# Six staging buffers for the first weights, split weight tiles shifted by one, and attention's first loads ahead of its constants

**Trace summary.** How to read it: one execution, slowest core, us unless ns; L and a number is a source line. 1 busy time by engine, 2 the same in 40 slices (tenths; PEclk the granted TensorE clock), 3 DMA queues, 4 the chain that set the end, 5 groups by cost and what they waited for, 6 DMA issues and landing times. The chain is left out here.

```text
span 3258.8 us, 56816 instructions
## 1 busy us (share of the span) xinstructions
PE 3111.4 (95%) x18944; PEld 2570.3 (79%) x18944; DVE 2010.9 (62%) x3788; ACT 1094.2 (34%) x1697; POOL 1408.8 (43%) x700
## 2 busy tenths in 40 slices
PE   5999999997999999999699999999997999999997
PEld 4888888886898899887477777777776888888886
DVE  4555655553344344434577777777755888888887
ACT  3332222221222222221377777777761000000000
POOL 2655555552223222322377777777762222222221
PEclk9999999998999999999799999999998999999998
DMA  5776656668334333433666666666675211112120
GB/s 198 261 256 234 237 215 242 236 226 329 101 126 135 116 116 129 135 103 103 154 166 165 170 169 169 169 170 169 166 227 210 72 65 71 64 64 71 58 73 36
DMA packets 271110, 503.12 MB, mean 154 GB/s; under 512 B 85072, under 2 KB 151248, under 8 KB 270800
## 3 DMA queue, kind: packets, MB, share of 16 engines
q1 hardware_dynamic: 194704, 433.72, 42.9%
q10 hardware_dynamic: 71744, 51.92, 4.9%
q0 software_dynamic: 4608, 16.78, 1.3%
HBM read 325.53 MB, written 176.55 MB: 154 GB/s over the span
## 5 line engine op out<-in xcount | busy, mean ns | idle before, releaser
L968 POOL TENSOR_TENSOR at_w_lo<-at_w_full,at_w_hi 128x1152 f16<-128x1152 f32 x256 | 610.8, 2386 | 280.6 <-ACT at_w_hi L953 279.0
L949 ACT ACTIVATE at_w_full<-at_ps_s 128x512 f32<-128x512 f32 (+3 forms) x768 | 364.9, 486 | 248.5 <-PE at_ps_s L1028 165.8
L1050 PE MATMUL at_ps_o<-at_v_parts,at_w_hi 128*128 128x195 bf16 x2304 | 409.3, 248 | 0.0
L1048 PE MATMUL at_ps_o<-at_v_parts,at_w_lo 128*128 128x130 bf16 x2304 | 391.2, 223 | 1.4 <-POOL at_w_lo L968 1.4
L998 PE MATMUL at_ps_m<-at_k_twice,at_q_split 128*128 128x512 f32 (+2 forms) x768 | 332.4, 435 | 36.4 <-DMA at_k_twice<-k_hi_d 22.3
L1096 DVE CUSTOM_DVE_ANT_0 at_masked<-at_ps_m,at_mask_q 128x384 bf16<-128x384 f32 (+3 forms) x512 | 267.6, 523 | 130.6 <-PE at_ps_m L998 93.7
L1443 DVE SCALAR_TENSOR_TENSOR ff_vx<-ff_h_x,ff_w 128x1024 bf16<-128x1024 f32 x256 | 315.3, 1232 | 4.5
L953 ACT ACTIVATE at_w_hi<-at_w_full 128x1152 f16<-128x1152 f32 x256 | 298.1, 1164 | 8.1
L70 PE MATMUL pr_ps_q<-pr_xt_hi,fr_w_hi 128*128 128x256 f32 x960 | 272.6, 284 | 12.6 <-POOL pr_xt_lo L475 10.1
L1021 PE MATMUL at_ps_s<-at_q_shift,at_k_rest 128*128 128x512 f32 (+2 forms) x768 | 264.9, 345 | 5.9 <-DMA at_k_rest<-k_lo_d 5.9
L71 PE MATMUL pr_ps_q<-pr_xt_lo,fr_w_hi 128*128 128x256 f32 x960 | 270.1, 281 | 0.0
(11 more groups left out here) (158 smaller groups left out, 7625.2 us busy)
## 6 DMA issues: line engine op xcount, KB each, us to landing
fr_xt_raw<-in_x_t SPq DMA_DIRECT2D x64, 512.0 KB, 5.2
at_k_twice<-k_hi_d SPq DMA_DIRECT2D x128, 256.0 KB, 5.5
v_parts_d<-kv_cv_parts SPq DMA_DIRECT2D x32, 780.0 KB, 6.6
at_v_parts<-v_parts_d SPq DMA_DIRECT2D x64, 390.0 KB, 3.3
kv_w_raw<-in_ctx_t SPq DMA_DIRECT2D x32, 512.0 KB, 6.7
kv_w_raw<-in_ctx_v SPq DMA_DIRECT2D x32, 512.0 KB, 6.9
k_hi_d<-kv_ck_hi SPq DMA_DIRECT2D x32, 512.0 KB, 2.6
k_lo_d<-kv_ck_lo SPq DMA_DIRECT2D x32, 512.0 KB, 3.0
```

What stands on the lines that cost most here:

```text
L949: act.activation(w_full[:, p, at + start:at + last], ps_s[slot % 2][:, start - first:last - first], ACT.Exp, scale=DH ** -0.5).then_inc(w_ ...
L968: pool.tensor_tensor(w_lo[:, p, :], w_full[:, p, :], w_hi[:, p, :], ALU.subtract).then_inc(w_lo_ready, 1)
L1048: pe.matmul(o_tile(i, VLESS), w_lo[:, p, at:at + P], v_parts[:, u, j, 0:VLESS], start=opens, stop=False, skip_group_check=True)
L1050: mm = pe.matmul(o_tile(i, VCOLS), w_hi[:, p, at:at + P], v_parts[:, u, j, :], start=False, stop=j == min(i, TPB // 2), skip_group_check=True)
```

**Starting point.**

| what | before |
|---|---|
| time, median of 3 (lowest to highest) | 3256.39 us (3255.75 to 3265.4) |
| the profiled execution's own time | 3260.53 us |
| its span in the profile | 3258.8 us |
| TensorE busy | 3111.4 us (95%) |
| VectorE busy | 2010.9 us (62%) |
| ScalarE busy | 1094.2 us (34%) |
| GpSimd busy | 1408.8 us (43%) |
| busiest of 40 slices for the DMA (733 to 815 us) | 329 GB/s |
| TensorE's wait for the second query block's low part | 6.0 us |

**Reference program.**

```python
QKV = jnp.einsum('bsd,ed->bse', X, W_in) + b_in
Q, K, V = jnp.split(QKV, 3, axis=-1)
Q, K = rope(Q, D // 2), rope(K, D // 2)
A = jnp.sum(feature_map(K) * V, axis=-2)          # feature_map: x / max(norm(x), 1e-12)
Y = jnp.einsum('bsd,ed->bse', A[:, None, :] * Q, W_out) + b_out
attn = Y + X
x = _layernorm(x + attn)
x = _layernorm(x + causal_softmax_attention(x, ctx, ctx))
h = jax.nn.relu(x @ W1 + b1)
alpha = jax.nn.softmax(h @ W2 + b2, axis=-1)
x = _layernorm(x + sum_k(alpha[..., k] * (U[k] @ (V[k] @ x))))
```

**Change tried.** The weights of keys and values are staged in six buffers, four of them tiles that are idle so early, and the bias is loaded by SyncE after the ninth piece. The split weight row blocks go ahead of the context by one step: block 0 is done before the first context tile, block t + 1 with tile t, and none with the last tile; the store of the last context rows is cut in two. In the attention stage the first loads no longer wait for the constants, two fills move from VectorE to GpSimd, and a semaphore of their own releases the load of the shift row.

```diff
--- before.py
+++ after.py
         ps_o = c.ps("pr_ps_o", [P, D])
         ps_t = c.ps("pr_ps_t", [P, C, P])
 
-        w_loaded = [c.sem(f"kv_w_loaded{i}") for i in range(2)]
+        staged = [w_raw[:, 0, :], w_raw[:, 1, :], k_rows[:, :], v_rows[:, :],
+                  rot[:, :, :].rearrange("p f d -> p (f d)"), acc[:, :]]
+        STAGED = len(staged)
+        w_loaded = [c.sem(f"kv_w_loaded{i}") for i in range(STAGED)]
         w_hi_ready, w_lo_ready = c.sem("kv_w_hi_ready"), c.sem("kv_w_lo_ready")
         bias_loaded, ones_ready = c.sem("kv_bias_loaded"), c.sem("kv_ones_ready")
...
                         return v_t[bass.ds((n - 3 * C) * 2 * P, 2 * P), :].rearrange("(c p) r -> p c r", p=P)
                     return u_t[bass.ds((n - 3 * C - KR // P) * P, P), :]
 
-                def begin(t, kind):
-                    sp.wait_ge(ck_lo_ready, t * 2 + 1)
+                def load_context(t):
+                    sp.wait_ge(ck_lo_ready, t * 2 + 2)
                     sp.dma_start(ck_raw, ctx_t[bass.ds(t * P, P), :]).then_inc(ck_loaded, 16)
                     sp.wait_ge(cv_low_ready, t + 1)
                     sp.dma_start(cv_raw.rearrange("p (e n) -> p e n", e=2),
                                  ctx_v[bass.ds(t * 2 * P, 2 * P), :].rearrange("(e p) n -> p e n", p=P)
                                  ).then_inc(cv_loaded, 16)
-                    store_rows(t * 2, k_hi_d, k_lo_d, t)
-                    sp.wait_ge(ck_lo_ready, t * 2 + 2)
+
+                def load_weight_rows(n, kind):
+                    sp.wait_ge(ck_lo_ready, n * 2 + 1)
                     raw = ck_raw.rearrange("p (c r) -> p c r", c=2) if kind == "v" else ck_raw
-                    sp.dma_start(raw, weight_rows(kind, t)).then_inc(ck_loaded, 16)
-
-                def store_rows(m, hi_d, lo_d, n):
+                    sp.dma_start(raw, weight_rows(kind, n)).then_inc(ck_loaded, 16)
+
+                def store_hi(m, hi_d, n):
                     sp.wait_ge(ck_hi_ready, m + 1)
                     sp.dma_start(hi_d[bass.ds(n * P, P), :], ck_hi[:, :].bitcast(F32)).then_inc(ck_hi_stored, 16)
+
+                def store_lo(m, lo_d, n):
                     sp.wait_ge(ck_lo_ready, m + 2)
                     sp.dma_start(lo_d[bass.ds(n * P, P), :], ck_lo[:, :].bitcast(F32)).then_inc(ck_lo_stored, 16)
 
-                def end(t):
-                    store_rows(t * 2 + 1, w_hi_d, w_lo_d, t)
+                def store_rows(m, hi_d, lo_d, n):
+                    store_hi(m, hi_d, n)
+                    store_lo(m, lo_d, n)
+
+                def store_values(t):
                     sp.wait_ge(cv_low_ready, t + 2)
                     sp.dma_start(v_parts_d[bass.ds(t * 2 * P, 2 * P), :].rearrange("(e p) n -> p e n", p=P),
                                  cv_parts[:, :, :].rearrange("p (e t) v -> p e (t v)", e=2)).then_inc(cv_stored, 16)
+
+                def begin(t, kind):
+                    load_context(t)
+                    store_rows(t * 2 + 1, k_hi_d, k_lo_d, t)
+                    load_weight_rows(t + 1, kind)
+
+                def end(t):
+                    store_rows(t * 2 + 2, w_hi_d, w_lo_d, t + 1)
+                    store_values(t)
 
                 def load_weight(half, i, loaded):
...
                     sp.sem_inc(stored, 16)
                 load(0, 0)
                 for n in range(PIECES):
-                    if n >= 2:
-                        sp.wait_ge(w_lo_ready, n - 1)
-                    sp.dma_start(w_raw[:, n % 2, :], w_in_t[(n % C) * P:(n % C + 1) * P,
-                                 D * (1 + n // C):D * (2 + n // C)]).then_inc(w_loaded[n % 2], 16)
+                    if n >= STAGED:
+                        sp.wait_ge(w_lo_ready, n - STAGED + 1)
+                    sp.dma_start(staged[n % STAGED], w_in_t[(n % C) * P:(n % C + 1) * P,
+                                 D * (1 + n // C):D * (2 + n // C)]).then_inc(w_loaded[n % STAGED], 16)
+                    if n == C:
+                        sp.dma_start(bias[:, :], b_in[:, D:3 * D].to_broadcast([P, KV])).then_inc(bias_loaded, 16)
                 load(1, 1)
                 sp.wait_ge(w_lo_ready, PIECES)
+                load_weight_rows(0, "q")
+                store_rows(0, w_hi_d, w_lo_d, 0)
                 begin(0, "q")
-                for low, high, kinds in ((1, 4, "qq"), (4, 5, "qo"), (5, 8, "oo"), (8, 9, "o1"), (9, 12, "11"),
-                                         (12, 13, "1v"), (13, 14, "vv"), (14, 15, "vu"), (15, 16, "uu")):
+                for low, high, kind in ((1, 4, "q"), (4, 8, "o"), (8, 12, "1"), (12, 14, "v"), (14, 16, "u")):
                     with sp.Fori(low, high) as pair:
                         for u in range(2):
                             load(pair * 2 + u, u)
                             end(pair * 2 + u - 2)
-                            begin(pair * 2 + u - 1, kinds[u])
+                            begin(pair * 2 + u - 1, kind)
                 end(TILES - 2)
-                begin(TILES - 1, "u")
+                load_context(TILES - 1)
                 sp.wait_ge(x_lo_ready, TILES + 1)
                 load_block(0)
                 for stored in (ck_hi_stored, ck_lo_stored):
                     sp.wait_ge(stored, 16 * (ROWS - 4) + 16)
                 for i in range(C):
-                    if i == C // 2:
-                        end(TILES - 1)
+                    if i == 1:
+                        store_hi(ROWS - 1, k_hi_d, TILES - 1)
+                    if i == 3:
+                        store_lo(ROWS - 1, k_lo_d, TILES - 1)
                     if i < C - 1:
                         sp.wait_ge(w_free, i + 1)
                     else:
                         sp.wait_ge(k_ready, TILES)
                     load_weight(0, i, wq_loaded[i])
+                store_values(TILES - 1)
                 sp.wait_ge(rot_read, TILES + 1)
                 load_angles(0)
...
-                act.dma_start(bias[:, :], b_in[:, D:3 * D].to_broadcast([P, KV])).then_inc(bias_loaded, 16)
...
                                    ACT.Copy).then_inc(cv_mid_ready, 1)
 
                 def context(t):
-                    rows(t * 2)
+                    rows(t * 2 + 1)
                     values(t)
-                    rows(t * 2 + 1)
+                    rows(t * 2 + 2)
 
                 def split_block(n, hi):
...
                 for n in range(PIECES):
-                    act.wait_ge(w_loaded[n % 2], 16 * (n // 2 + 1))
-                    act.activation(w_hi[:, n // C, n % C, :], w_raw[:, n % 2, :], ACT.Copy).then_inc(w_hi_ready, 1)
+                    act.wait_ge(w_loaded[n % STAGED], 16 * (n // STAGED + 1))
+                    act.activation(w_hi[:, n // C, n % C, :], staged[n % STAGED], ACT.Copy).then_inc(w_hi_ready, 1)
+                rows(0)
 
...
                 square(TILES - 2)
-                context(TILES - 1)
+                rows(ROWS - 1)
+                values(TILES - 1)
                 act.wait_ge(ck_lo_ready, ROWS + 1)
...
+                rows(0)
...
                 root(TILES - 2)
-                context(TILES - 1)
+                rows(ROWS - 1)
+                values(TILES - 1)
                 for stored in (ck_hi_stored, ck_lo_stored):
                     pool.wait_ge(stored, 16 * ROWS + 16)
...
                     dve.wait_ge(w_hi_ready, n + 1)
-                    dve.tensor_tensor(w_lo[:, n // C, n % C, :], w_raw[:, n % 2, :], w_hi[:, n // C, n % C, :],
+                    dve.tensor_tensor(w_lo[:, n // C, n % C, :], staged[n % STAGED], w_hi[:, n // C, n % C, :],
                                       ALU.subtract).then_inc(w_lo_ready, 1)
+                dve.wait_ge(w_lo_ready, PIECES)
                 dve.wait_ge(bias_loaded, 16)
...
         v_loaded = [c.sem(f"at_v_loaded{i}") for i in range(2)]
-        cleared, consts = c.sem("at_cleared"), c.sem("at_consts")
+        cleared, consts, filled = c.sem("at_cleared"), c.sem("at_consts"), c.sem("at_filled")
...
-        CONSTS = 9
+        CONSTS = 6
 
...
                     sp.sem_inc(o_stored[u], 16)
-                sp.wait_ge(consts, CONSTS)
                 load_wide(first_head)
                 load_wide(second_head)
                 load_rest(first_head)
                 load_values(first_head)
                 load_wide(head(0, 2))
+                sp.wait_ge(filled, 2)
                 load_shift(first_head)
                 heads(sp, period)
...
                                    fill=MASKED, base=0, channel_multiplier=-1).then_inc(consts, 1)
+                pool.wait_ge(consts, CONSTS)
+                pool.memset(q_shift[DH:P, :, :].bitcast(F32), 0.0).then_inc(filled, 1)
+                pool.wait_ge(filled, 1)
+                pool.memset(k_rest[DH:P, :, :].bitcast(F32), 1.0).then_inc(filled, 1)
                 heads(pool, period)
 
...
                 dve.memset(mx2[:, :, :, :], -3.0e38).then_inc(consts, 1)
-                dve.memset(q_shift[DH:P, :, :].bitcast(F32), 0.0).then_inc(consts, 1)
```

(4 more changed lines are left out.)

**Effect.** Run time went down by 1.1%.

| | before | after |
|---|---|---|
| time, median (lowest to highest) | 3260.77 us (3255.75 to 3265.4, 4 runs) | 3223.82 us (3223.52 to 3224.72, 4 runs) |
| the profiled execution's own time, and its span | 3260.53, 3258.8 us | 3224.72, 3222.6 us |
| TensorE busy | 3111.4 us | 3108.3 us |

The ratio is 0.9887, 95% interval 0.9868 to 0.9907: 36.9 us less (1.13% of 3260.77), where the interval allows 30 to 43 us. The time of before differs from the 3256.39 us that the prediction started from because it had one run more by now; the four scatter over nearly 10 us.

A forecast was written before the change was run, and what follows sets the result against it. TensorE is busy 95% of the span, so time comes back only where it stands idle. The terms 13 + 9 + 8 = 30 us, taken from 3256.4 us, give 3226 us, range 3215 to 3240.

The forecast's parts named there:

- First weights: Start of keys and values: six buffers leave loads limited by bytes, second tile ready about 48.5 us; 13 us gained.
- 13, not 20: Start of keys and values: gain counted as 13 us, not 20, as first weight rows precede the second tile's split.
- End of keys and values: Last tile keeps one staged row block instead of two, so final store and later weight loads go earlier; 9 us net.
- Part of the second block's 6 us wait: At the end of keys and values, part of this TensorE wait was to go, within the 9 us net.
- Attention: Start of the attention stage: loads no longer wait for the constants, so TensorE's 22.3 us idle shrinks by 8 us.
- The way to slower: Keys and values: shift makes GpSimd's chain late, 1.3 us at each of 31 tiles, 40 us, ending near 3266; slower 0.02.

**Why the prediction was right in its sum, and where its terms were off.**

**The main cause.** The six staging buffers for the first weights, together with the bias load that they move, carry the gain: a kernel with this part alone is 25.4 us under the 3261 us of before. A kernel with only attention's earlier loads is 11.7 us under it (7.8 us of it seen in the trace as a shorter first wait), and one with only the weight row blocks shifted by one step is the same as before (ratio 0.9998, 0.9989 to 1.0008). The three add to 38 us; the whole change measured 36.9 us. That the two agree so well may be in part luck: each of the three is measured against the same kernel before, and in the profiles each has an attention stage 3.4 us or more shorter than before, although two of them do not touch it, so this difference may be counted three times. How much of the 25.4 us is the buffers and how much the bias load was not run apart. TensorE's first matmul comes at 13.3 us instead of 15.8 us in both kernels that have this part, and at 15.4 and 15.6 us in the two that keep the old bias load, so at most some 2.5 us look like the bias load's.

**The sum.** The forecast was 3226 us, measured were 3223.8 us; the range of 3215 to 3240 us holds it. The gain was forecast at 30 us and measured at 36.9 us; that the times still lie only 2 us apart is in part luck, as the kernel before measured 3260.8 us and not the 3256.4 us that the forecast started from.

**First weights, forecast 13 us.** The forecast was that six buffers let the loads run limited by bytes, where two made each of them wait for a split. The mechanism held, with its sizes off: from 12 to 28 us the DMA engines are full (share 1.01) and move 398 GB/s, where before they moved 196 GB/s over the first weights. The last piece was to be split near 38 us, by loads at 329 GB/s; it was done at 35.2 us. From there to the second tile the forecast counted some 10.5 us, since GpSimd takes the first weight rows ahead of that tile's split, and 10.4 us it was: the tile was put at 48.5 us and started at 45.6 us, against 63.1 us before, 17.5 us less. The forecast's own 48.5 us would have made 14.6 us, not 13, and nothing in it tells where the difference went. It left out what comes behind the 8.0 us wait in front of the second tile: TensorE then runs at a granted clock of 0.50 for over 4 us, and of the 17.5 us 15.1 us are left when VectorE reads the last tile's values. So the term of 13 us measured 15.1 us. The cost of the shift in it was sized too small as well: "13, not 20" makes it 7 us, but with the six buffers and no shift the last tile is 25.0 us early, so the shift costs 9.9 us there. With the second tile's split put ahead of the first weight rows the 8.0 us wait went, but a wait of 4.0 us came at the third tile, and the kernel took 3221.0 us, 2.8 us less.

**End of keys and values, forecast 9 us net.** The forecast was that one staged row block less on the last tile lets the final store and the reload of the weights go earlier. ScalarE copies the first queries 24.4 us earlier than before, VectorE reads the last tile's values 15.1 us earlier, so 24.4 - 15.1 = 9.3 us were gained between the two. The kernel with the shift alone gains 9.1 us there, the one with the buffers alone loses 1.3 us, so this is the shift's. As forecast, the 10.1 us wait for the first block's low part went, and part of it came back as a DMA wait, which grew from 2.5 us to the 3.8 us of the changed kernel. Before, it read:

```profile
PE pr_ps_q L70 <- DMA fr_w_lo<-w_lo_d: 2.5, 2, 1.9
```

The windows from the last tile's values to the second block of queries hold the same matmuls, in 41.0 us of the kernel before and 31.5 us of the changed one (from:to, us, busy and instructions of TensorE, its weight loads, VectorE, ScalarE and GpSimd, granted clock, DMA share, GB/s):

```profile
763.00:804.00 41.00, 28.09 (x209) 27.51 (x208) 3.98 (x6) 4.42 (x9) 5.00 (x2) 0.83 1.02 411
```

```profile
748.00:779.50 31.50, 27.64 (x208) 26.95 (x207) 3.84 (x5) 4.24 (x9) 0.55 (x1) 0.89 1.03 416
```

The DMA engines are full in both. The forecast's 25 us for 8 MB is what 329 GB/s give, the mean of a slice of the page, which mixes full and idle time; where the engines are full they move 416 GB/s. The Trainium skill, page "DMA: Bandwidth & Descriptors", section "Specifications", puts the fabric's ceiling at 435 GB/s; the trace comes to 96% of it.

**A step that missed.** "Part of the second block's 6 us wait" was to go too; it is 6.0 us in both. ScalarE splits that block right behind its last query copies (at 802.8 us, 0.7 us after the copies start, before; at 778.5 us after copies at 777.8 us, after the change), and GpSimd's subtraction follows that. By these rows the wait hangs on ScalarE's order of work and moves with it, whenever the loads come; no run turned that order.

**Attention, forecast 8 us.** The first loads were to start with the stage and not behind its constants. They do, and the first keys are waited for 14.3 us instead of 22.3: 8.0 us.

**What made the sum better than its terms.** 15.1 + 9.3 + 8.0 are 32.4 us, while the spans differ by 36.2 us. Between the first queries and the attention stage 1.4 us are lost again, which was not traced. Against that the attention stage is 13.4 us shorter (885.8 us against 899.2 us), 5.4 us more than its term. About 4 us of this is one head's period near the end of the stage, 17.8 us in the profiled execution of before, which takes 13.7 to 14.0 us in every other profile, even of kernels whose attention stage is unchanged. The rest is of the size by which profiles of one and the same attention code differ: 888.7 us with attention's earlier loads alone, 885.8 us in the whole change. So some 4 to 5 us of the measured gain were in no term of the forecast. The time of before also scatters, from 3254 to 3269 us in 18 runs, while the changed kernel stays within 1.2 us in four; why was not settled.

**The way to slower, forecast 3266 us.** GpSimd's chain of splits was to come late for every tile. It does for one, the second: after it the changed kernel shows no wait for a tile's low part, since GpSimd is ready with the third tile at 62.7 us, well before TensorE, which takes 22 us for a tile and started the second at 45.6 us, asks for it.

**What to carry to other kernels.**

Work moved from the end of a pipeline to its start is paid for at the start, if the first useful item stands behind it in an engine's order: here the shift of the weight row blocks took 9 us off one end of the keys and values and put nearly 10 us on the other, and only the other parts made the change look like a gain in all of it. So a change of several parts is worth splitting, and the order of the first few items on every helper engine, roots and small operations included, is worth reading item by item. The price of the 8.0 us wait on TensorE was the idle time and, behind it, 2.4 us of slow matmuls.

**What the runs showed of the hardware.**

A wait of 8.0 us cost TensorE more than itself: its granted clock was 0.50 over the next 4.4 us and 0.91 over the 5 us after that, and 2.4 us of lead were gone by the last tile. With the second tile's split put first, a wait of 4.0 us at the third tile did the same: behind it the clock was 0.50 from 65 to 70 us. With the six buffers alone a wait of 0.33 us left the clock at 1.00.

The length of one wait did not decide it alone. With the shift alone, TensorE went through the first weights with waits of at most 2.1 us, and yet from 29 to 32 us its clock was 0.50 and a matmul took 0.63 us instead of 0.40 us; the kernel before, with waits of up to 2.0 us over the same loads, kept 1.00 from 20 to 60 us.

With two buffers and each load waiting for a split, the DMA engines moved 196 GB/s from 5 to 60 us at a share of 0.60; with six they moved 398 GB/s from 12 to 28 us at a share of 1.01.
